# A graph-attention kernel whose warm-up is eleven short dummy matmuls, not four longer ones

## What was changed

The warm-up's count goes from 4 to 11 and its moving width from 256 columns to 128. In all it moves 1,408 columns where it moved 1,024, and it loads its one-column stationary operand eleven times instead of four. Each float32 matmul of it appears in the trace as two instructions, so there are 22 where there were 8.

```diff
     LAST = PAIRS - 1
-    WARM_UP = 4
+    WARM_UP = 11
+    WARM_UP_COLS = 128
     HALF = D // 2
...
             for _ in range(WARM_UP):
-                nc.tensor.matmul(ps_r[:1, 0, :D // 2], nc.const_aps.tensor(0.0, [P, 1]),
-                                 nc.const_aps.tensor(0.0, [P, D // 2]), start=True, stop=True)
+                nc.tensor.matmul(ps_r[:1, 0, :WARM_UP_COLS], nc.const_aps.tensor(0.0, [P, 1]),
+                                 nc.const_aps.tensor(0.0, [P, WARM_UP_COLS]), start=True, stop=True)
             for c in range(CH - 1):
                 project_first("q", ps_r, c)
                 project_first("k", ps_s, c)
```

## The computation

```python
q = heads(x @ Wq + bq)
k = heads(x @ Wk + bk)
v = heads(x @ Wv + bv)
scores = jnp.einsum('bhqd,bhkd->bhqk', q, k) * scale
scores = jnp.where(mask[:, None] == 0, -jnp.inf, scores)
attn = jax.nn.softmax(scores, axis=-1)
out = jnp.einsum('bhqk,bhkd->bhqd', attn, v)
out = out.transpose(0, 2, 1, 3).reshape(b, s, D_MODEL)
return _layernorm(x + out @ Wo + bo)
```

## Baseline

| what | value |
|---|---|
| time, median of 2 runs | 125.69 us (124.23 to 127.15) |
| time of the profiled execution | 123.35 us |
| its span, first to last instruction, slowest core | 121.6 us |
| spans of the eight cores | 118.6 to 121.6 us |
| TensorE matmul busy | 109.6 us, 90% of the span |
| VectorE busy | 80.0 us, 66% |
| ScalarE busy | 66.0 us, 54% |
| GpSimd busy | 50.9 us, 42% |
| TensorE's share of the chain that ended last | 81% |
| VectorE's share of that chain | 9% |
| transfers' share of that chain | 3% |

### One profiled run, no edit

One profiled execution on the slowest core, in us unless ns is written; L12 is line 12 of the kernel. 1 busy time (PEld: TensorE's weight loads), 2 busy tenths in 40 slices (PEclk: granted clock), 3 DMA queues, 4 the chain that ended last, 5 costly groups with the idle time before them and its releaser, 6 DMA issues.

```text
span 121.6 us, 3348 instructions; the slowest of 8 cores (118.6 to 121.6 us)
## 1 busy us (share of the span) xinstructions
PE 109.6 (90%) x1428; PEld 88.1 (72%) x1428; DVE 80.0 (66%) x113; ACT 66.0 (54%) x107; POOL 50.9 (42%) x59
## 2 busy tenths in 40 slices
PE   7799999999997799999999399699999999997940
PEld 2378888888884788888878287587888888876830
DVE  0427874764999998940769729399957775731571
ACT  4233526489222052499621893531996649958851
POOL 1000000000398399999390232627954696043130
PEclk9999988888999999999999999999999999999995
DMA  3799999958980000041000330020224021432204
GB/s 93 154 265 296 276 285 339 347 145 181 362 293 0 5 0 0 26 107 49 0 0 5 88 88 5 5 86 5 61 69 135 0 89 27 154 86 88 90 0 173
DMA packets 9183, 13.60 MB, mean 112 GB/s; under 512 B 1360, under 2 KB 3920, under 8 KB 9168
## 3 DMA queue, kind: packets, MB, share of 16 engines
q1 hardware_dynamic: 8736, 12.99, 36.3%
q10 hardware_dynamic: 432, 0.39, 1.0%
HBM read 9.18 MB, written 2.10 MB: 93 GB/s over the span
## 4 chain that ended last, share of the span: by engine, by line
PE 81%; DVE 9%; issue 3%; DMA 3%; ACT 1%; SPq 0%; ACTq 0%
PE ps_r L795 12%; PE ps_r L796 11%; PE ps_r L797 11%; PE ps_r L903 6%; PE ps_r L907 6%; PE ps_r L904 6%; PE ps_r L886 5%; DVE wo_lo L586 4%; PE ps_s L867 4%; PE ps_r L805 3%; PE ps_r L809 3%; DMA x_raw<-in_xT 3%; PE ps_r L813 3%; PE ps_s L813 2%; PE ps_s L809 2%
## 5 line engine op out<-in xcount | busy, mean ns | idle before, releaser
L355 POOL TENSOR_TENSOR resid<-resid,bo_rows 128x512 f32<-128x512 f32 x8 | 11.8, 1494 | 31.4 <-DMA resid<-in_x 31.4
L461 ACT COPY w_stage<-w_stage 32x512 f32<-32x512 f32 x32 | 19.7, 616 | 5.2 <-PE ps_r L886 4.5
L339 POOL TENSOR_TENSOR x_raw<-x_raw,row_max 128x1024 f32<-128x1024 f32 x8 | 15.2, 1904 | 15.1 <-DVE row_max L636 15.1
L346 POOL TENSOR_TENSOR x_raw<-x_raw,row_inv 128x1024 f32<-128x1024 f32 x8 | 15.2, 1904 | 4.6 <-DVE row_inv L642 4.6
L903 PE MATMUL ps_r<-wo_hi,oT_hi 128*128 128x512 f32 (+1 forms) x36 | 13.0, 368 | 0.8 <-ACT oT_hi L468 0.8
L640 DVE TENSOR_REDUCE row_sum<-x_raw 128x16 f32<-128x1024 f32 x8 | 9.7, 1214 | 6.0 <-ACT x_raw L451 6.0
L795 PE MATMUL ps_r<-wv_hi,x_hi 128*128 128x512 f32 x32 | 12.9, 405 | 0.0
L904 PE MATMUL ps_r<-wo_lo,oT_hi 128*128 128x512 f32 (+1 forms) x36 | 12.9, 366 | 0.0
L796 PE MATMUL ps_r<-wv_lo,x_hi 128*128 128x512 f32 x32 | 12.5, 390 | 0.0
L797 PE MATMUL ps_r<-wv_hi,x_lo 128*128 128x512 f32 x32 | 12.5, 390 | 0.0
L630 DVE TENSOR_TENSOR x_raw<-ps_s,no_edge 128x1024 f32<-128x1024 f32 x8 | 9.4, 1209 | 2.2 <-PE ps_s L867 2.2
(11 more groups left out here) (82 smaller groups left out, 230.9 us busy)
## 6 DMA issues: line engine op xcount, KB each, us to landing
resid<-in_x SPq DMA_DIRECT2D x4, 512.0 KB, 8.2
w_stage<-w_stage SPq DMA_DIRECT2D x32, 64.0 KB, 2.0
x_raw<-in_xT SPq DMA_DIRECT2D x7, 256.0 KB, 8.1
out<-resid SPq DMA_DIRECT2D x7, 256.0 KB, 2.1
w_stage<-in_Wk SPq DMA_DIRECT2D x4, 256.0 KB, 7.9
w_stage<-in_Wv SPq DMA_DIRECT2D x4, 256.0 KB, 10.0
x_raw<-in_Wo SPq DMA_DIRECT2D x4, 256.0 KB, 9.0
w_stage<-in_Wq SPq DMA_DIRECT2D x3, 256.0 KB, 8.3
```

The source lines that it names most:

```text
L339: nc.gpsimd.tensor_tensor(scores[p % SB], scores[p % SB], row_max[:, p % SB, :].unsqueeze(2).to_broadcast([P, HEADS, NODES]), ALU.subtract ...
L346: nc.gpsimd.tensor_tensor(scores[p % SB], scores[p % SB], row_inv[:, p % SB, :].unsqueeze(2).to_broadcast([P, HEADS, NODES]), ALU.mult).th ...
L355: nc.gpsimd.tensor_tensor(resid[:, p, :], resid[:, p, :], bo_rows[:], ALU.add).then_inc(resid_biased, 1)
L461: nc.scalar.copy(probsT[p % 2][quadrant(b, h), h], blocksT[p % 2][quadrant(b, h), h]).then_inc(diag_copied, 1)
```

## Measured

Change in run time: -4.3%.

The changed kernel took 121.78 us (median of 12 executions, 119.44 to 123.49), the kernel before 125.64 us (10 executions, 124.23 to 128.44). The medians differ by 3.9 us, or 3.1%. The ratio over the executions that count as undisturbed is 0.957, 95% interval 0.946 to 0.967; only two of the changed kernel's timed executions, 119.44 and 120.34 us, count as that, so the ratio is lower than the medians'. The kernel is faster, by more than was predicted.

What follows compares the result with a forecast made beforehand. TensorE was taken to wait for the first x and Wq chunk, then be bound by its own speed. Counting 0.3 to 1 us off 123.35 us, with 125.69 held somewhat high, it predicted 124.7 us, 8 in 10 between 122.8 and 126.6.

Steps and rivals of the forecast that it cites:

- The start: At the first products: idle gap filled, late cores at 2.4 GHz by about 6.2 us instead of 9.6, worth 1.7 us.
- How much of that reaches the end: At the end of the slowest core: little, 0.3 to 1 us, as the throttle takes back part of an early start.
- the sum: At the first products: 1.7 - 0.4 = 1.3 us gained on slow starters, 0 to 0.5 us lost on other cores.
- The level of before: Whole kernel: gain counted from the profiled 123.35 us, with the median of before, 125.69, taken as somewhat high.
- The other side: Whole kernel: longer unbroken work brings the throttle sooner and the 0.5 us later start is kept, for 126.5 us.

## Afterwards

### Why the prediction was wrong

- **The start: right.** It was foretold that the longer warm-up would fill the idle gap, end near 5.6 us and let late cores reach full speed some 3.4 us sooner. At the 1.2 GHz level it ended at 5.61 us (0.76 + 4.85 on core 0), and none of the eight cores was at half speed in its second group of four products. Over all traces of this case, 1 of 40 cores was with 1,408 warm-up columns and 22 of 48 with about 1,024. The first score began 0.7 us sooner on the mean, and 1.9 us sooner on the latest core (32.7 against 34.6 us).
- **How much of that reaches the end: about right in size, by a wrong reason.** 0.3 to 1 us was counted. With the columns alone changed, cores that kept their clock were 1.0 and 0.5 us shorter. Added to the eleven short matmuls, the columns gave 1.6 us on one chip and cost 0.4 on another. The reason given was that core 7, at full speed from its first product, ended no sooner than core 1, with a lower mean clock, 0.950 against 0.966, so that the throttle took back what the early start won. The trace of before shows another cause of the lower clock. Core 7 ran at half clock right behind both of its stops for instructions, and core 1 behind neither (its granted clock is 1.00 from 33 to 118 us). Core 4 was as fast from its first product and ended first of all, at 118.6 us. Core 7 by stretches (after the stretch and its length come the busy times of TensorE, its weight loads, VectorE, ScalarE and GpSimd; then the granted clock, the DMA share and GB/s):

```profile
66.20:69.40 3.20, 3.20 (x9) 2.48 (x8) 0.00 (x0) 3.10 (x6) 1.54 (x1) 0.50 0.37 92
...
76.40:79.60 3.20, 3.20 (x9) 2.46 (x8) 3.20 (x3) 1.78 (x3) 1.05 (x3) 0.50 0.06 21
```

- **The step that failed: the sum took the warm-up's length for all that the change alters.** The change also puts 14 more matmuls and 14 more weight loads ahead of everything, and that moves the places at which TensorE goes over to the next fetched block of instructions. In the kernel before, one such place fell in 128 tiny score matmuls at 75 us, just after the fetch had gone out, and TensorE stood idle for 0.8 to 1.2 us on all eight cores with no wait to blame. A fetch was followed by work only 2.2 to 3.1 us after it began, and the 84 tiny matmuls that were left took 1.24 us. In the changed kernel the fetch goes out over 4 us ahead of these scores, no core stops there, and the burst takes 1.70 us where it took 2.90. **This is the main cause of the outcome.** With eleven matmuls of 93 columns, so the old length and the new count, the mean span of a core fell by 2.5 and 2.7 us on two chips and 1.8 to 2.5 on a third; 1.6 us of it is the stretch with that stop. With seven of 146 columns, the stop was also gone and a core was 2.0 to 2.6 us shorter. With four of 352, so the new length and the old count, the stop stayed on all eight cores.
- **The gap was in the trace before.** The row stood in the timeline of every core with idle time put down to "issue" in the middle of a run of like instructions. It was not asked what makes such a gap, nor whether the change moves it.
- **The level of before: unsteady.** The gain was counted off the profiled 123.35 us, which gives 122.4 to 123.1 us; the forecast of 124.7 us is what the same gain leaves of 125.69 us, the median that was called somewhat high. It was not high: ten executions gave 125.64, and the profiled one lay below all ten. From the right level the counted gain leads to 124.6 to 125.3 us, so the level does not explain the miss of 2.9 us; the missing term does.
- **The other side: not seen where it was timed, seen elsewhere.** The feared way was that the longer unbroken work brings the throttle. In 13 recorded executions where the change was first timed no pair of cores was held at a clock of about 0.82 to the end. On two other chips 26 of 48 pairs were, and the changed kernel took 132.15 and 131.30 us there, where the kernel before took 125.76 and 130.71 with 7 of 56 pairs. The size foreseen, 126.5 us, was too small for it.
- **What stays open.** The profiled executions differ by 2.8 us per core, the medians of the times by 3.9. The other executions of before in that comparison left no spans, so the last 1 us can't be placed; that the profiled execution of before was faster than all the others goes the right way. Of the 2.5 us per core that went with the count, 0.9 us lies outside the stretch with the stop, and its cause is argued only: cores falling to half clock less often. Nor is it shown why a fetch goes out where it does.

### What to carry to other kernels

Six or fourteen more matmuls at the very start moved the places at which TensorE went over to a newly fetched block of instructions, and where such a place fell in a dense run of tiny matmuls (128 in 1.7 us here), that was worth a microsecond or more, 70 us later. So look in the trace before for idle time named "issue" inside a run of like instructions, and when an edit changes the instruction count, try the edit once with the count kept and once with the count alone: here seven or eleven shorter warm-ups of the old total length had most of the gain. Time a warm-up on more than one chip, as on two of them the one with more columns had 49 of 96 pairs of cores held at a clock of about 0.82, and the shorter ones 12 of 92.

### What was not expected of the hardware

- A stop for instructions can cost more than its idle time. With four warm-up matmuls the attention's stop was 1.5 to 2.5 us, and 12 of 22 cores ran at half clock behind it; those took 7.8 to 8.5 us for a stretch that took the others 6.1 to 6.8. With seven or eleven, 13 of 52 cores did, at 7.6 to 8.2 against 5.6 to 6.6 us. On core 7 of the changed kernel's trace, products of 512 columns start 0.43 us apart from 66.9 to 69.5 us.
- Pairs of cores can be held at a granted clock of 0.81 for the rest of an execution. Core 6 of the changed kernel on such a chip, by stretches, in the same columns:

```profile
0.00:9.00 9.00, 7.77 (x38) 5.38 (x39) 2.55 (x5) 3.04 (x5) 0.36 (x7) 1.00 0.63 170
9.00:20.00 11.00, 11.00 (x45) 9.15 (x44) 7.20 (x13) 4.38 (x8) 0.00 (x0) 0.84 0.96 287
20.00:100.00 80.00, 78.21 (x1024) 64.64 (x1023) 55.28 (x70) 42.06 (x67) 41.23 (x34) 0.81 0.31 85
```

  Core 0 of the same execution stays at 1.00 through the same three stretches and ends at 117.1 us, core 6 at 127.9. The Trainium skill, "TensorE: Matmul & The Clock Gate", section "Seeing it yourself", tells of a peak-current limiter that takes a whole die to 13/16 of full clock and holds it. The level agrees with the 0.81 of the trace. The extent does not: here it was pairs of cores, often one pair of a die and not the other. In the traces first compared every core was granted 0.81 from about 14 to 16 us until 26 to 31 us and full clock again behind it, with both kernels.
- On the two chips where such pairs were common, the warm-ups of 1,408 columns met it in 49 of 96 pairs (26 of 48 with eleven matmuls, 23 of 48 with four) and those of 1,024 columns in 12 of 92 (5 of 36 with eleven, 7 of 56 with four). Counted by executions, all 24 with 1,408 columns had at least one such pair, and 11 of 23 with about 1,024. So it goes with the columns, not with the count. Why a microsecond more of dummy matmuls at the start should bring it on was not settled: that it makes more cores start their products at full speed together is a guess. Where the change was first timed it never came (0 of 52 pairs), and on the third chip of the experiments the long warm-ups were not run.
